# One pass over three projections in the opening of a gated cross-attention block

## The chip, the cores and the metric

One Trainium2 chip, 8 NeuronCores, one program on all of them. Every core works on 2 of the 16 batches; the cores exchange nothing. The metric is the device time in microseconds of the slowest core, from one launch.

## What is computed

The reference, cut to what matters here (D = 512, 16 heads of 64, 16 batches of 512 rows, all float32):

```python
def block(x, ctx):
    q, k, v = layernorm(x) @ Wq, ctx @ Wk, ctx @ Wv          # 512 -> 1024, 16 heads of 64
    s = einsum('bhqd,bhkd->bhqk', q, k) / sqrt(64)
    s = where(abs(i - j) > 128, -inf, s)                     # a band of 128 keys either side
    x = x + tanh(g_xattn) * (softmax(s) @ v) @ Wo
    n = layernorm(x); p = shift_down_one_row(n)
    r = sigmoid((mu_r * n + (1 - mu_r) * p) @ W_r.T)
    k2 = relu((mu_k * n + (1 - mu_k) * p) @ W_k.T) ** 2
    return x + tanh(g_ffn) * r * (k2 @ W_v.T)
```

## The kernel before

**Every float32 product is three matmuls.** A matrix is split into a high half (ACT rounds it to the PE's fp32r type, `chunk_hi`, L788) and a low half (the matrix less its high half, on DVE, L921, or on POOL, L1135, both called `chunk_lo`). A product is high·high, high·low and low·high (`PRODUCTS`, L30), accumulated in one PSUM bank of 128x512. The contraction of 512 goes in `DT` = 4 chunks of 128, so one 128x512 result is 12 matmuls.

**The work is a written-out list.** `PLAN` (L154) begins with `startup()` (L99 to L111). Each engine walks the same list and does its own share of every entry, in that order: for `split` ACT makes the high half and DVE or POOL the low half; for `job` PE fills a bank, ACT evicts the high half (`job_hi_part`, L795) and DVE the low half (`job_lo_part`, L929 for k, L932 otherwise); `stats` and `apply` are the layer norm of a tile of x on DVE (L937 to L947), with the reciprocal root on POOL (L1147). An engine that waits in one entry holds back all its later ones. PE only sees jobs in the opening: k of step 0, v of tiles 0 and 1, then in turn transposes of the normed x tiles (`turn_x`, L550) and v of tiles 2 and 3, and then k of step 1 (`job("k", 1)`), q of step 0 and so on.

**Loads.** The order of the `split` entries is also the order of the loads (`CHUNKS`, L156). SP issues them ahead, 256 KB each, into the ten slots of `first_stage` (L423): ctx chunk 0, Wk of pair 0, ctx chunks 1 to 3, then the four chunks of Wv, Wq, and on. Then come x, more weights, the second batch's ctx and x. After the k of step 0 is evicted, SP copies it to `k_twice` (`double_k`, L453), which the scores (L606) read.

**Who makes which low half** goes by position in that list (L162, L163): of the first 15 chunks those at positions 6, 8, 9, 10 and 12 are POOL's, the rest DVE's.

```python
BY_VECTOR = [c for n, c in enumerate(CHUNKS[:15]) if n not in (6, 8, 9, 10, 12)]
BY_POOL = [c for c in CHUNKS if c not in BY_VECTOR]
```

Before, positions 5 to 8 are Wv chunks 0 to 3, so POOL has Wv chunks 1 and 3.

**The first key projection** (`project_qk` with `first`, L559 to L573) waits before each matmul for just the half that it needs. **The value projection** (`project_v`, L579) of tile 0 waits per chunk for both halves (L585, L586). Banks go round four in the opening (`BANK_OF`, L213): k, v of tile 0 and v of tile 1 have one each.

Of the kernel before, what the change touches and what calls it, by code (L numbers as in the profile page):

```python
# [22 lines left out]
P = 128  # L23
# [5 lines left out]
HI, LO = 0, 1  # L29
PRODUCTS = ((HI, HI), (HI, LO), (LO, HI))  # L30
# [4 lines left out]
DT = 4  # L35
# [55 lines left out]
def split(*chunk):  # L91
    return ("split", chunk)


def job(*what, half=None):
    return ("job", what, half)


def startup():  # L99
    out = [split("ctx", 0, 0), split("k", 0)] + [split("ctx", 0, d) for d in range(1, DT)]  # L100
    out += [split("v", 0, d) for d in range(DT)]
    out += [job("k", 0), ("stats", 0, 0), job("v", 0, 0, 0), ("stats", 0, 1), ("apply", 0, 0), split("q", 0),
            job("v", 0, 0, 1), ("apply", 0, 1), ("stats", 0, 2), ("stats", 0, 3), split("k", 1),
            job("x", 0, 0), job("v", 0, 0, 2), ("apply", 0, 2), ("apply", 0, 3), split("ctx", 1, 0), job("x", 0, 1),
            job("v", 0, 0, 3), job("x", 0, 2), job("x", 0, 3), split("ctx", 1, 1), job("k", 1),
            split("ctx", 1, 2), job("q", 0), split("ctx", 1, 3), ("stats", 1, 0), split("q", 1), ("stats", 1, 1),
            job("v", 1, 0, 0), ("apply", 1, 0), ("stats", 1, 2), job("v", 1, 0, 1), ("apply", 1, 1), ("stats", 1, 3),
            job("q", 1), ("apply", 1, 2)]
    out += [("scores", 0, 0), job("x", 1, 0), ("apply", 1, 3), job("x", 1, 1), job("v", 1, 0, 2), ("scores", 0, 1),
            job("x", 1, 2), job("x", 1, 3), job("v", 1, 0, 3), ("scores", 0, 2)]  # L110
    return out  # L111
# [39 lines left out]
AFTER_STEPS = [("mr", 2), ("mr", 3)] + [("mv", d) for d in range(DT)]  # L151

PARTS_OF_PLAN = [startup()] + [one_step(s) for s in range(1, LAST + 2)]
PLAN = [u for part in PARTS_OF_PLAN for u in part]  # L154
JOBS = [u[1] for u in PLAN if u[0] == "job" and u[2] != 0]
CHUNKS = [u[1] for u in PLAN if u[0] == "split"] + AFTER_STEPS  # L156
# [50 lines left out]
def job_value(what):  # L207
    return JOBS.index(what) + 1
# [7 lines left out]
def weights_for(name, s):  # L216

    pair, b = STEPS[s]
    return (name, pair, "again") if b == 1 and pair >= AGAIN else (name, pair)
# [6 lines left out]
def program(nc, x, ctx_t, g_attn, g_mix, wq, wk, wv, wo, mix_w, mu_of, out):  # L226
# [4 lines left out]
    with ExitStack() as es:  # L231
# [6 lines left out]
        def at(name, offset, shape, dt=F32):  # L238
            return nc.alloc_sbuf_tensor_at(name, shape, dt, offset=base + offset)
# [4 lines left out]
        def sem(name):  # L244
            return es.enter_context(nc.semaphore(name))


        ctxT = [at(f"ctxT{b}", (16 * b) * KB, [P, 2, DT, N], F32R) for b in range(BATCHES)]
        xT = [at(f"xT{b}", (32 + 16 * b) * KB, [P, 2, DT, N], F32R) for b in range(BATCHES)]
        wqk = at("wqk", 64 * KB, [P, 2, 2, 2, DT, P], F32R)  # L250
        wv_p = at("wv_parts", 80 * KB, [P, 2, DT, 512], F32R)
        q_stack = at("q_stack", 96 * KB, [P, 2, 2, N], F32R)
        k_twice = at("k_twice", 104 * KB, [P, 2, 2, N], F32R)
        v = [at(f"v{b}", (112 + 16 * b) * KB, [P, TILES, VH, 2, HEAD], F32R) for b in range(BATCHES)]
# [69 lines left out]
        split_hi, split_by_vector, split_by_pool = sem("split_hi"), sem("split_by_vector"), sem("split_by_pool")  # L324
# [7 lines left out]
        job_full, job_hi, job_done = sem("job_full"), sem("job_hi"), sem("job_done")  # L332
# [17 lines left out]
        def split_done(chunk):  # L350
            if chunk in BY_VECTOR:
                return split_by_vector, BY_VECTOR.index(chunk) + 1
            return split_by_pool, BY_POOL.index(chunk) + 1
# [25 lines left out]
        def job_bank(what):  # L379
            return (job_ps + out_ps)[BANK_OF[JOBS.index(what)]]  # L380
# [157 lines left out]
        def _(pe):  # L538
            def bank_free(what):
                n = JOBS.index(what)  # L540
                before = [m for m in range(n) if BANK_OF[m] == BANK_OF[n]]
                if before:
                    pe.wait_ge(job_done, before[-1] + 1)

            def turn_x(what):
                _, b, t = what
                bank_free(what)
                pe.wait_ge(x_normed, TILES * b + t + 1)
                for d in range(DT):
                    last = pe.transpose(job_bank(what)[:, d * P:(d + 1) * P], xn_tile(b, t)[:, d * P:(d + 1) * P], ident[:, :])  # L550
                last.then_inc(job_full, 1)

            def project_qk(what, half):

                name, s = what
                pair, b = STEPS[s]
                bank = job_bank(what)
                src = xT[b] if name == "q" else ctxT[b]
                first = name == "k" and s == 0  # L559
                if half != 1:  # L560
                    bank_free(what)
                    if not first:
                        pe.wait_ge(*split_done(weights_for(name, s)))
                    if name == "q":
                        pe.wait_ge(job_done, job_value(("x", b, TILES - 1)))
                order = [(d, a, c) for d in range(DT) for a, c in PRODUCTS]
                count = len(order)
                for n in {None: range(count), 0: range(count // 2), 1: range(count // 2, count)}[half]:
                    d, a, c = order[n]
                    if first and (a, c) == (HI, HI):  # L570
                        pe.wait_ge(split_hi, max(CHUNKS.index(chunk) for chunk in (("ctx", b, d), weights_for(name, s))) + 1)
                    elif first:
                        pe.wait_ge(*split_done(("ctx", b, d) if c == LO else weights_for(name, s)))  # L573
                    last = pe.matmul(bank[:, :], wqk[:, pair % 2, "qk".index(name), a, d, :], src[:, c, d, :],  # L574
                                     start=n == 0, stop=n == count - 1)
                if half != 0:
                    last.then_inc(job_full, 1)

            def project_v(what):  # L579

                _, b, g, t = what
                bank_free(what)
                for d in range(DT):
                    if t == 0:
                        pe.wait_ge(*split_done(("v", g, d)))  # L585
                        pe.wait_ge(*split_done(("ctx", b, d)))  # L586
                    for a, c in PRODUCTS:
                        last = pe.matmul(job_bank(what)[:, :], ctxT[b][:, a, d, t * P:(t + 1) * P], wv_p[:, c, d, :],  # L588
                                         start=d == 0 and (a, c) == (HI, HI), stop=d == DT - 1 and (a, c) == (LO, HI))
                last.then_inc(job_full, 1)  # L590

            def scores(s, i):
                if (s, i) == (0, 0):
                    pe.wait_ge(other_rows_zero, 2)
                if i == 0:
                    pe.wait_ge(q_stacked, 64 * (s + 1))
                    pe.wait_ge(k_doubled, 64 * (s + 1))
                    pe.wait_ge(job_done, job_value(("k", s)))
                if TILES * s + i > 0:
                    pe.wait_ge(masked, 2 * (TILES * s + i))  # L600
                queries = slice(i * P, (i + 1) * P)
                keys = slice(KEYS_OF[i][0] * P, (KEYS_OF[i][-1] + 1) * P)
                n = len(KEYS_OF[i]) * P
                for h in range(2):

                    pe.matmul(score_ps[h][:, 0:n], q_stack[:, s % 2, h, queries], k_twice[:, s % 2, h, keys], start=True, stop=False)  # L606
                for h in range(2):

                    last = pe.matmul(score_ps[h][:, 0:n], q_stack[:, s % 2, h, queries], k_lo[:, s % 2, h, keys], start=False, stop=True)  # L609
                last.then_inc(scored, 1)  # L610
# [107 lines left out]
            for kind, *what in PLAN:  # L718
                if kind == "job":
                    which, half = what  # L720
                    if which[0] == "x":
                        turn_x(which)
                    elif which[0] == "v":
                        project_v(which)
                    else:
                        project_qk(which, half)
                elif kind == "scores":
                    scores(*what)
                elif kind == "turn":
                    turn_probs(*what)  # L730
                elif kind == "values":
                    times_v(*what)
                elif kind == "proj":
                    project_out(*what)
# [513 lines left out]
```

## Time and profile before

| | us |
|---|---|
| median of 3 runs | 385.75 (385.56 to 387.16) |
| the profiled execution, device time | 385.75 |
| its span on the slowest core (core 0) | 383.3 |
| spans of the eight cores | 380.9 to 383.3 |
| PE busy on core 0 | 369.9 (97% of the span) |

The profiled execution is the median run itself. Its device time is 2.45 us above the slowest core's span; sums below are made on the span and the 2.45 us are carried along. Times in rows are from the span's start on the core named.

### The profile page before, as it was taken

The numbers are of one execution on the slowest core, as the hardware profiler recorded it, in microseconds if no ns is written. First come the engines' busy times: TensorE is split into PE (matmuls) and PEld (weight loads), VectorE is DVE, ScalarE is ACT, GpSimd is POOL, SyncE is SP. The second block draws the span as 40 slices with busy tenths as digits, with TensorE's granted clock in tenths as the row PEclk, the third lists the DMA queues.
The fourth block names the chain that finished last, engine by engine and source line by source line (L and its number), as shares of the span: only waits on it lengthen the run. The fifth ranks groups of instructions, "written<-read, shape, count | busy, mean of one in ns | idle before, by whom it ended". The sixth has DMA issues, their size and how long they took to land.

```text
span 383.3 us, 6233 instructions; the slowest of 8 cores (380.9 to 383.3 us)
## 1 busy us (share of the span) xinstructions
PE 369.9 (97%) x1974; PEld 315.9 (82%) x1974; DVE 279.0 (73%) x685; ACT 235.3 (61%) x563; POOL 158.9 (41%) x220
## 2 busy tenths in 40 slices
PE   6799999999999999999999999899999999999996
PEld 4577887998989988888889988777877888888885
DVE  4686867877897779456388778775879997589514
ACT  4454467888788886565478887885755343733410
POOL 1342224365436553503224654685646636161000
PEclk9899999999999999999999999999999999999999
DMA  7964543446654566233335457555166100002002
GB/s 176 311 170 107 129 92 88 110 103 175 165 124 128 163 166 168 57 79 84 83 74 128 122 146 188 136 158 152 27 211 199 58 2 27 2 0 82 29 0 109
DMA packets 29423, 43.40 MB, mean 113 GB/s; under 512 B 4176, under 2 KB 10576, under 8 KB 29392
## 3 DMA queue, kind: packets, MB, share of 16 engines
q1 hardware_dynamic: 29392, 43.01, 42.3%
q8 instruction: 16, 0.26, 0.3%
q14 instruction: 15, 0.12, 0.1%
HBM read 20.98 MB, written 5.24 MB: 68 GB/s over the span
## 4 chain that ended last, share of the span: by engine, by line
PE 81%; DVE 7%; ACT 3%; DMA 3%; POOL 3%; issue 2%; SPq 1%; DVEq 0%; POOLq 0%
PE job L574 18%; PE job L661 11%; PE score L669 9%; PE out L669 8%; PE job L588 8%; PE out L643 8%; PE tr L620 7%; PE score L606 4%; PE score L609 4%; PE out L588 2%; DMA first_stage<-wv 2%; DVE probs L957 2%; ACT probs L802 1%; DVE pT L970 1%; PE tr L681 1%
## 5 line engine op out<-in xcount | busy, mean ns | idle before, releaser
L1154 POOL TENSOR_SCALAR probs<-probs,inv_sums 128x256 f32<-128x256 f32 (+1 forms) x128 | 67.8, 544 | 121.1 <-DVE inv_sums L964 121.1
L802 ACT ACTIVATE probs<-probs,neg_max 128x256 f32<-128x256 f32 (+1 forms) x128 | 70.8, 558 | 15.9 <-DVE neg_max L957 15.6
L970 DVE TENSOR_TENSOR pT<-tr,pT 128x512 fp32r<-128x512 f32 (+1 forms) x96 | 53.1, 594 | 10.0 <-ACT pT L814 8.6
L957 DVE CUSTOM_DVE_ANT_0 probs<-score,band 128x256 f32<-128x256 f32 (+1 forms) x128 | 57.1, 482 | 3.1 <-PE score L609 2.4
L814 ACT ACTIVATE pT<-tr 128x512 fp32r<-128x512 f32 (+1 forms) x96 | 45.1, 520 | 17.7 <-PE tr L620 17.3
L574 PE MATMUL job<-ctxT,wqk 128*128 128x512 f32 x192 | 53.5, 414 | 1.6 <-DVE xT L932 0.5
L574 PE MATMUL job<-xT,wqk 128*128 128x512 f32 x180 | 47.2, 399 | 0.0
L643 PE MATMUL out<-pT,v 128*128 128x256 f32 (+3 forms) x256 | 42.4, 308 | 0.8 <-issue 0.8
L620 PE MATMUL tr<-ident,probs 128*128 128x128 f32 x320 | 43.1, 273 | 0.0
L574 PEld LDWEIGHTS job<-ctxT,wqk 128*128 128x128 f32 x192 | 34.3, 192 | 9.5 <-DVE ctxT L921 1.1
L643 PEld LDWEIGHTS out<-pT,v 128*128 128x128 f32 (+1 forms) x256 | 36.1, 161 | 3.7 <-issue 1.0
L620 PEld LDWEIGHTS tr<-ident,probs 128*128 128x128 f32 x320 | 36.9, 141 | 2.5 <-DVE pT L970 0.2
L588 PE MATMUL job<-wv_parts,ctxT 128*128 128x512 f32 x144 | 36.9, 405 | 1.9 <-DVE wv_parts L921 1.6
L574 PEld LDWEIGHTS job<-xT,wqk 128*128 128x128 f32 x180 | 32.7, 188 | 5.5
L588 PEld LDWEIGHTS job<-wv_parts,ctxT 128*128 128x128 f32 x144 | 27.2, 193 | 8.4 <-DVE wv_parts L921 2.0
L606 PE MATMUL score<-k_twice,q_stack 128*128 128x256 f32 (+1 forms) x128 | 30.0, 316 | 2.3 <-DMA q_stack<-q_parts 1.2
L978 DVE TENSOR_TENSOR out_sb<-out,low_half 64x512 f32<-64x512 f32 x24 | 16.4, 684 | 19.0 <-ACT low_half L820 16.5
L609 PE MATMUL score<-k_lo,q_stack 128*128 128x256 f32 (+1 forms) x128 | 29.4, 311 | 0.0
L606 PEld LDWEIGHTS score<-k_twice,q_stack 128*128 128x128 f32 x128 | 22.6, 188 | 8.1 <-DVE neg_max L957 1.9
L802 ACT ACTIVATION_READ_ACCUMULATOR probs<-probs,neg_max 128x1 f32 x128 | 24.6, 192 | 0.0
L1135 POOL TENSOR_TENSOR wqk<-ring,wqk 128x512 fp32r<-128x512 f32 x18 | 23.4, 1298 | 2.6 <-ACT wqk L788 2.6
L929 DVE TENSOR_TENSOR k_lo<-job,k_hi 64x512 fp32r<-64x512 f32 x32 | 22.0, 687 | 3.0 <-ACT k_hi L795 2.8
(134 smaller groups left out, 630.5 us busy)
## 6 DMA issues: line engine op xcount, KB each, us to landing
k_twice<-k_hi SPq DMA_DIRECT2D x64, 128.0 KB, 3.3
q_stack<-q_parts SPq DMA_DIRECT2D x64, 128.0 KB, 2.3
heads<-out_sb SPq DMA_DIRECT2D x12, 256.0 KB, 4.2
heads_raw<-heads SPq DMA_DIRECT2D x8, 384.0 KB, 5.3
ring<-wk SPq DMA_DIRECT2D x9, 256.0 KB, 4.6
ring<-wq SPq DMA_DIRECT2D x9, 256.0 KB, 3.1
x<-x SPq DMA_DIRECT2D x8, 256.0 KB, 7.9
ring<-wo SPq DMA_DIRECT2D x8, 256.0 KB, 3.6
```

Source lines behind the costliest of these rows:

```text
L574: last = pe.matmul(bank[:, :], wqk[:, pair % 2, "qk".index(name), a, d, :], src[:, c, d, :], start=n == 0, stop=n == count - 1)
L588: last = pe.matmul(job_bank(what)[:, :], ctxT[b][:, a, d, t * P:(t + 1) * P], wv_p[:, c, d, :], start=d == 0 and (a, c) == (HI, HI), stop= ...
L606: pe.matmul(score_ps[h][:, 0:n], q_stack[:, s % 2, h, queries], k_twice[:, s % 2, h, keys], start=True, stop=False)
L609: last = pe.matmul(score_ps[h][:, 0:n], q_stack[:, s % 2, h, queries], k_lo[:, s % 2, h, keys], start=False, stop=True)
L620: last = pe.transpose(tr_ps[h][:, j * P:(j + 1) * P], probs[:, h, (first + j) * P:(first + j + 1) * P], ident[:, :])
L643: last = pe.matmul(to.rearrange("p (n m) -> p n m", m=P), left, pT[:, h, part, span, :], start=(part, k) == (HI, 0), stop=(part, k) == (LO ...
L669: last = pe.matmul(bank, left(a, i), right(c, i), start=i == 0 and (a, c) == (HI, HI), stop=i == DT - 1 and (a, c) == (LO, HI))
L802: act.activation(probs[:, h, score_span(i)], probs[:, h, score_span(i)], ACT.Exp, bias=neg_max[:, c:c + 1], scale=-1.0, accum_out=sums[:, ...
L814: act.activation(pT[:, h, HI, first:first + n, :], tr_ps[h][:, 0:n * P].rearrange("p (n m) -> p n m", m=P), ACT.Copy).then_inc(tr_hi, 1)
L957: nc.vector.tensor_tensor_reduce(out=probs[:, h, score_span(i)], in0=score_ps[h][:, 0:n], in1=band[:, at_key:at_key + n], scale=-(HEAD ** ...
L970: dve.tensor_tensor(pT[:, h, LO, first:first + n, :], tr_ps[h][:, 0:n * P].rearrange("p (n m) -> p n m", m=P), pT[:, h, HI, first:first + ...
L1154: pool.tensor_scalar(probs[:, h, score_span(i)], probs[:, h, score_span(i)], inv_sums[:, c:c + 1], 1.0, ALU.mult, ALU.mult).then_inc(norme ...
```

## The change

In the list the four Wv chunks are split, and so loaded, in turn with the ctx chunks: ctx 0, Wk, Wv 0, ctx 1, Wv 1, ctx 2, Wv 2, ctx 3, Wv 3. By position POOL then has Wv chunks 2 and 3, and DVE all else of these nine. On PE the jobs k of step 0 and v of tiles 0 and 1 become one stream, `project_first`: for each chunk of the contraction three matmuls for k, three for v of tile 0 and three for v of tile 1, each after a wait for the half that it needs. Each job tells that it is full at its last matmul. The other engines' shares of the three jobs stay where they are in the list, and the count of matmuls, splits and loads stays as it is.

```diff
@@ -97,8 +97,9 @@
 
 
 def startup():
-    out = [split("ctx", 0, 0), split("k", 0)] + [split("ctx", 0, d) for d in range(1, DT)]
-    out += [split("v", 0, d) for d in range(DT)]
+    out = [split("ctx", 0, 0), split("k", 0), split("v", 0, 0)]
+    for d in range(1, DT):
+        out += [split("ctx", 0, d), split("v", 0, d)]
     out += [job("k", 0), ("stats", 0, 0), job("v", 0, 0, 0), ("stats", 0, 1), ("apply", 0, 0), split("q", 0),
             job("v", 0, 0, 1), ("apply", 0, 1), ("stats", 0, 2), ("stats", 0, 3), split("k", 1),
             job("x", 0, 0), job("v", 0, 0, 2), ("apply", 0, 2), ("apply", 0, 3), split("ctx", 1, 0), job("x", 0, 1),
@@ -556,25 +557,43 @@
                 pair, b = STEPS[s]
                 bank = job_bank(what)
                 src = xT[b] if name == "q" else ctxT[b]
-                first = name == "k" and s == 0
                 if half != 1:
                     bank_free(what)
-                    if not first:
-                        pe.wait_ge(*split_done(weights_for(name, s)))
+                    pe.wait_ge(*split_done(weights_for(name, s)))
                     if name == "q":
                         pe.wait_ge(job_done, job_value(("x", b, TILES - 1)))
                 order = [(d, a, c) for d in range(DT) for a, c in PRODUCTS]
                 count = len(order)
                 for n in {None: range(count), 0: range(count // 2), 1: range(count // 2, count)}[half]:
                     d, a, c = order[n]
-                    if first and (a, c) == (HI, HI):
-                        pe.wait_ge(split_hi, max(CHUNKS.index(chunk) for chunk in (("ctx", b, d), weights_for(name, s))) + 1)
-                    elif first:
-                        pe.wait_ge(*split_done(("ctx", b, d) if c == LO else weights_for(name, s)))
                     last = pe.matmul(bank[:, :], wqk[:, pair % 2, "qk".index(name), a, d, :], src[:, c, d, :],
                                      start=n == 0, stop=n == count - 1)
                 if half != 0:
                     last.then_inc(job_full, 1)
+
+            def project_first():
+
+                jobs = (("k", 0), ("v", 0, 0, 0), ("v", 0, 0, 1))
+                for d in range(DT):
+                    for what in jobs:
+                        for a, c in PRODUCTS:
+                            if what == ("k", 0):
+                                weights, left, right = ("k", 0), wqk[:, 0, 1, a, d, :], ctxT[0][:, c, d, :]
+                                of_ctx, of_weights = c, a
+                            else:
+                                t = what[-1]
+                                weights, left, right = ("v", 0, d), ctxT[0][:, a, d, t * P:(t + 1) * P], wv_p[:, c, d, :]
+                                of_ctx, of_weights = a, c
+                            if (a, c) == (HI, HI):
+                                pe.wait_ge(split_hi, max(CHUNKS.index(chunk) for chunk in (("ctx", 0, d), weights)) + 1)
+                            elif of_ctx == LO:
+                                pe.wait_ge(*split_done(("ctx", 0, d)))
+                            else:
+                                pe.wait_ge(*split_done(weights))
+                            last = pe.matmul(job_bank(what)[:, :], left, right, start=d == 0 and (a, c) == (HI, HI),
+                                             stop=d == DT - 1 and (a, c) == (LO, HI))
+                        if d == DT - 1:
+                            last.then_inc(job_full, 1)
 
             def project_v(what):
 
@@ -718,7 +737,11 @@
             for kind, *what in PLAN:
                 if kind == "job":
                     which, half = what
-                    if which[0] == "x":
+                    if which == ("k", 0):
+                        project_first()
+                    elif which in (("v", 0, 0, 0), ("v", 0, 0, 1)):
+                        pass
+                    elif which[0] == "x":
                         turn_x(which)
                     elif which[0] == "v":
                         project_v(which)
```

## Rows read from the trace of the kernel before

**Rows 1.** The page's first line.
```profile
span 383.3 us, 6233 instructions; the slowest of 8 cores (380.9 to 383.3 us)
```
**Rows 2.** Windows of core 0, opening and rest: busy us and count by engine, PEclk, DMA.
```profile
0.00:28.50 28.50, 22.61 (x87) 16.39 (x87) 18.51 (x34) 13.05 (x22) 9.16 (x18) 0.94 0.81 220
28.50:383.30 354.80, 347.32 (x1888) 299.49 (x1888) 260.51 (x652) 222.23 (x542) 149.69 (x202) 1.00 0.40 105
```
**Rows 3.** Spans and mean granted clock of two cores.
```profile
core 0: 383.3 us, clock 0.995
...
core 4: 380.9 us, clock 1.000
```
**Rows 4.** Timeline, core 0, PE: start, us, group, [idle before <-releaser].
```profile
5.26 2.96 PE L574 MATMUL job<-ctxT,wqk 128*128 128x512 f32 x7 [0.35 <-ACT wqk L788]
...
12.53 0.98 PE L588 MATMUL job<-wv_parts,ctxT 128*128 128x512 f32 x3 [1.60 <-DVE wv_parts L921]
13.82 3.67 PE L588 MATMUL job<-wv_parts,ctxT 128*128 128x512 f32 x9 [0.31 <-POOL wv_parts L1135]
...
20.47 0.66 PE L550 MATMUL out<-ident,first_xn 128*128 128x128 f32 x4
...
28.49 2.79 PE L574 MATMUL job<-ctxT,wqk 128*128 128x512 f32 x11 [0.48 <-DVE xT L932]
```
**Rows 5.** Timeline, core 4, PE.
```profile
13.06 2.67 PE L588 MATMUL job<-wv_parts,ctxT 128*128 128x512 f32 x9 [1.24 <-POOL wv_parts L1135]
...
18.72 0.66 PE L550 MATMUL out<-ident,first_xn 128*128 128x128 f32 x4 [0.26 <-DVE first_xn L947]
...
26.74 3.02 PE L574 MATMUL job<-ctxT,wqk 128*128 128x512 f32 x12 [0.48 <-DVE xT L932]
```
**Rows 6.** Timeline, core 0, ACT.
```profile
8.78 0.63 ACT L788 ACTIVATE ctxT<-first_stage 128x512 fp32r<-128x512 f32 x1 [1.18 <-DMA first_stage<-ctx_t]
...
11.12 1.97 ACT L788 ACTIVATE wv_parts<-first_stage 128x512 fp32r<-128x512 f32 x3 [1.71 <-DMA first_stage<-wv]
...
13.43 0.63 ACT L788 ACTIVATE wv_parts<-first_stage 128x512 fp32r<-128x512 f32 x1 [0.34 <-DMA first_stage<-wv]
...
13.97 0.58 ACT L795 ACTIVATE k_hi<-job 128x512 fp32r<-128x512 f32 x1
```
**Rows 7.** Timeline, core 0, DVE.
```profile
11.79 0.69 DVE L921 TENSOR_TENSOR wv_parts<-first_stage,wv_parts 128x512 fp32r<-128x512 f32 x1 [1.65 <-ACT wv_parts L788]
...
14.58 1.39 DVE L929 TENSOR_TENSOR k_lo<-job,k_hi 64x512 fp32r<-64x512 f32 x2 [0.27 <-ACT k_hi L795]
...
16.00 0.69 DVE L937 BATCH_NORM_STATS2 stats<-x 128x6 f32<-128x512 f32 x1
...
18.15 0.69 DVE L932 TENSOR_TENSOR v<-job,v 128x512 fp32r<-128x512 f32 x1 [0.94 <-ACT v L795]
...
18.76 0.68 DVE L937 BATCH_NORM_STATS2 stats<-x 128x6 f32<-128x512 f32 x1
...
19.87 0.54 DVE L947 TENSOR_SCALAR first_xn<-x,mean_var,rstd 128x512 f32<-128x512 f32 x1
...
21.18 0.69 DVE L932 TENSOR_TENSOR v<-out,v 128x512 fp32r<-128x512 f32 x1 [0.77 <-ACT v L795]
```
**Rows 8.** Timeline, core 0, POOL.
```profile
12.48 1.28 POOL L1135 TENSOR_TENSOR wv_parts<-first_stage,wv_parts 128x512 fp32r<-128x512 f32 x1 [10.12 <-ACT wv_parts L788]
```
**Rows 9.** Timeline, core 0, SP's queue.
```profile
14.57 2.61 SPq L453 DMA_DIRECT2D k_twice<-k_hi  x4
```
**Rows 10.** Line L606 by source, core 0: ns min/median/max, first to last start.
```profile
L606 PE MATMUL score<-k_twice,q_stack x128: 277/333/442, 42.6 to 270.3; 128*128 128x256 f32 x64, 128*128 128x384 f32 x64
```
**Rows 11.** Windows of core 0; the columns as in Rows 2.
```profile
13.80:17.40 3.60, 3.58 (x10) 2.82 (x11) 2.92 (x6) 0.75 (x2) 1.43 (x2) 0.59 1.04 283
17.40:20.50 3.10, 3.10 (x14) 2.22 (x12) 2.08 (x5) 1.12 (x2) 0.92 (x2) 0.92 1.05 281
```
**Rows 12.** Timeline, core 7, PE.
```profile
7.69 4.51 PE L574 MATMUL job<-ctxT,wqk 128*128 128x512 f32 x9 [0.65 <-ACT ctxT L788]
```

## The prediction

> **What bounds the kernel now.** The page's first line gives the span to set the sums against, 383.3 us [rows 1]. Cut in two where the second key projection begins, at 28.5 us, the span shows two regimes [rows 2]. Behind the cut PE is busy 347.32 of 354.80 us: it is the bound, and little waits there to be won back. Ahead of it PE is busy 22.61 of 28.50 us: 5.9 us of waits, the only place that this change touches. So the question is when the second key projection starts.
>
> That its start sets the end can be read from two cores. Core 0 ends at 383.3 and core 4 at 380.9 [rows 3]. The second key projection starts at 28.49 on core 0 [rows 4] and at 26.74 on core 4 [rows 5]. From there to the end it is 354.8 and 354.2 us: of 1.75 us difference in the start all arrives at the end. I carry a shift of that start one for one to the time.
>
> **What sets that start.** On core 0 PE's waits in the opening are 1.60 us for the first Wv chunk and 0.31 for POOL's low half of the second, and 0.48 at the second key projection itself, for DVE [rows 4]. The first 1.60 us look like what the change fills: k is done at 12.53 - 1.60 = 10.93 and PE has nothing else. But who needs k at 10.93? ACT evicts it only at 13.97, right behind its split of the last Wv chunk at 13.43 [rows 6]: three idle us of k already. From there DVE is a chain with two waits in it [rows 7]: k's low half 14.58 to 16.00, statistics of x tile 0, a wait of 0.94 for v of tile 0 until 18.15, statistics of tile 1 at 18.76, the norm of tile 0 at 19.87, a wait of 0.77 for v of tile 1 until 21.18. The transposes of x tile 0 on PE start at 20.47, as soon as that norm is out [rows 4]. So DVE's order holds PE, and DVE's chain starts with **k**, not with v.
>
> **The change part by part.**
>
> *Loads.* Nine loads, the same sizes; only what lands in which place of the order changes. ACT's splits give the places on core 0 [rows 6]: place 4 at 8.78, places 5, 6 and 7 at 11.12, 11.79 and 12.45 (three splits in 1.97 us), place 8 at 13.43. ctx chunk 3 moves from place 4 to place 7, so k's last third can't be had before 12.45, where before it was there at 8.78. Wv 0 moves from place 5 to place 2, Wv 1 from 6 to 4; Wv 2 and Wv 3 move to 6 and stay in 8.
>
> *The PE stream to k's end.* Wv 2 is POOL's now, in place 6, where Wv 1 was POOL's before. POOL started that subtraction at 12.48 [rows 8] and PE was released at 13.82 [rows 4]; the place is the same, so I take 13.82 again. The wait is in v's second product of chunk 2, and PE goes in order: behind it stand five products of chunk 2 and only then k's three of chunk 3. Eleven matmuls took 2.79 us in the last of rows 4: 0.24 from start to start and 0.4 for the last one to end. So five take 13.82 to 15.02, and k is full at 15.02 + 2 x 0.24 + 0.4 = 15.9, five us later than before. The low half of ctx 3 (12.45 + 0.67 for ACT + 0.74 for DVE, as for Wv 0 from 11.12 over 11.79 [rows 7] to 12.53 [rows 4]) is there at 13.9 and is hidden. If nothing of POOL's held PE, k would still end at about 13.9 + 0.24 + 0.4 = 14.5: later than ACT's 13.97 either way.
>
> *DVE's chain.* ACT evicts k at 15.95 instead of 13.97; the low half on DVE follows 0.61 behind, as before (13.97 to 14.58), at 16.55. Then, by the durations of rows 7: k's low half 1.42, to 17.97; statistics 1.21 (16.00 to 18.15 - 0.94), to 19.18. v of tile 0 is full at about 16.65 and evicted by 17.3: the wait of 0.94 is gone. Its low half 0.61, to 19.79; statistics 1.11, to 20.90; the norm, and PE's transposes 0.60 behind its start, at **21.50**. They started at 20.47: +1.03. DVE then comes to v of tile 1 at 21.44 with no wait, 0.26 later than the 21.18. Of 1.71 us of waits removed, 1.97 us of late k have eaten all.
>
> *PE from there on.* From 20.47 to 28.49 PE ran the work between with the one wait of 0.48 [rows 4]: 7.54 us of work. 21.50 + 7.54 = 29.04, and DVE's chain, 0.26 late, is no longer what ends last. That is **+0.55**.
>
> *The gap.* v of tile 1 is full at about 17.4 (nine products from 15.02). PE then has nothing until 21.50: a gap of 4.1 us, with the transposes and v of tile 2 behind it. Before there was none at this point. What a gap does here is seen once in the trace: after the 1.60 us before 12.53, PE's granted clock reads 0.59 from 13.8 to 17.4 and 0.92 from 17.4 to 20.5 [rows 11]: 0.41 x 3.6 / 0.5 + 0.08 x 3.1 / 0.5 = 3.4 us at 1.2 GHz in place of 2.4. Nine matmuls took 3.67 us there [rows 4] and 2.67 on core 4, where that gap was 1.24 us and came in another place [rows 5]. Bounds for this gap: nothing, if the low stretch falls into the gap itself; 1.7 us for one such stretch filled with work (half of 3.4), 3.4 for two. I take **+2.0**: the gap is two and a half times as long as the one that cost this core 1.0 on nine matmuls, and the slowest of eight cores counts, so the worst case of eight.
>
> *What is free.* SP's four copies of k (issued 14.57 to 17.18 [rows 9]) come 2 us later, and with them the small loads queued behind; the scores that read them start at 42.6 [rows 10], 25 us on. POOL's reciprocal roots and its low half of the next Wk are 0.3 us later with DVE, ahead of 29.04. PE's added waits (36 where there were 20) cost by the rows nothing to perhaps 0.07 us each; most are ahead of 13.82, where PE waits for POOL anyway; taken as 0.
>
> *Sum.* +0.55 + 2.0 = +2.55 on the device time of 385.75, which is also the median of the runs: 388.3.
>
> *A rule against the stream's own speed.* On core 7 nine matmuls of the first key projection, which wait chunk by chunk, took 4.51 us [rows 12], 0.50 each: with the waits in them, the pace of 1.2 GHz (512 columns take 0.43), and core 0's first seven took 2.96 us [rows 4], 0.42 each. Core 0's later ones ran at 0.24. The Trainium skill (TensorE: Matmul & The Clock Gate, "HAM oscillation — how this bites in real kernels") says that where a chunk's matmuls are shorter than the wait for the next load, every chunk starts at the low clock. By the rows nine matmuls per chunk instead of three fill the waits better, and I leave the stream at 0.24 from 13.82 on; by the rule it stays at 0.43 there, and the sum is that of rival 3.
>
> **The rivals.** A change of 0.5% is 1.9 us, about what a measurement of this kernel can tell from none.
>
> 1. *Late k, no low clock.* All as above but the clock: +0.55, and some more for a core with later loads: 386.4. For it: a low stretch may fall into the gap. Against: on eight cores it would have to on each. Chance 0.21.
>
> 2. *The other side: faster.* The place is the 1.60 us gap before 12.53 and the low clock behind it. If the interleaved stream fills that gap on core 0, and k is not late, then core 0 runs as core 4 did, whose x transposes began at 18.72 [rows 5] and whose span is 2.4 us shorter [rows 3]: 383.3, beyond the 0.5%. It decides if k is evicted by about 14 and the transposes start before 18.7. Against: ctx 3 in place 7 is not on the chip before 12.45. Chance 0.05. Halfway, with k full at 14.5 because POOL does not hold PE, the chain gives 20.1 for the transposes and 27.7 for the second key projection: 384.9, no change that can be measured; chance 0.08.
>
> 3. *The stream itself runs low.* Eight matmuls from 13.82 to k's end at 0.43: 17.5 instead of 15.9, +1.6, and the gap behind is the same: 389.9. For it: rows 12. By the skill's rule above this would be the likeliest. Chance 0.10.
>
> That the change does not do what it says is no case here: order of loads, owners of low halves and order on PE all follow from the list.
>
> **How the numbers follow.** The forecast, late k and a low stretch behind the gap, has 0.56; its own range is +1.9 to +3.9, or 387.7 to 389.7. With rival 3 slower by over 0.5% gets 0.66; rivals 1 and the half of 2 are within 0.5%: 0.29; faster 0.05. The range from 386.0 to 390.3 takes in rival 1 below and rival 3 above and leaves out rival 2 and two low stretches on top of rival 3.
>
> **What would show it.** Right: ACT's k_hi at about 16 and behind the last split by two us; the wait of PE within the stream ended by POOL's wv_parts; no DVE wait for v of tiles 0 and 1; PE idle some 4 us before the transposes of x tile 0 at about 21.5; a granted clock under 1 in the windows right behind them; the second key projection at about 31 on the slowest core; its distance to the end still 354 to 355. Wrong: k_hi near 14; the transposes before 20.5; the clock at 1.00 from 21 to 28 on every core; or a later start that does not arrive at the end.

## The result, and the profile after

The changed kernel takes 390.87 us (median of 6 runs, 389.37 to 391.21) against 386.13 for the kernel before beside it (6 runs): a ratio of 1.011, 95% interval 1.0094 to 1.0127, or 3.6 to 4.9 us more. The forecast was 2.55 more, 388.3, with a range from 386.0 to 390.3. The direction was right, the size was not, and the median lies above the range. In e5, e5b and the first run of e6 too many executions fell in a slower state of the chip for a ratio; their profiles are from undisturbed executions and are used.

The profiled execution took 391.08 us. The first line of its page, and two cores of the view of all cores; core 3 is the earliest, core 0 the latest:

```profile
span 388.6 us, 6229 instructions; the slowest of 8 cores (385.0 to 388.6 us)
```

```profile
core 0: 388.6 us, clock 0.982
...
core 3: 385.0 us, clock 0.994
```

The timeline of core 0 (start, us, engine, group, idle before it and what ended that); it answers to [rows 4, 6, 7, 8]. L593 is the new stream, L607 the value projection, L569 the second key projection:

```profile
4.85 1.41 PE L593 MATMUL job<-ctxT,wqk 128*128 128x512 f32 x3
...
9.27 0.63 ACT L811 ACTIVATE wv_parts<-first_stage 128x512 fp32r<-128x512 f32 x1 [4.47 <-DMA first_stage<-wv]
...
9.95 1.95 PE L593 MATMUL job<-wv_parts,ctxT 128*128 128x512 f32 x3 [3.69 <-ACT wv_parts L811]
...
11.70 1.48 PE L593 MATMUL out<-wv_parts,ctxT 128*128 128x512 f32 x3
...
12.63 2.97 POOL L1158 TENSOR_TENSOR wv_parts<-first_stage,wv_parts 128x512 fp32r<-128x512 f32 x2 [10.27 <-ACT wv_parts L811]
...
15.54 1.12 PE L593 MATMUL out<-wv_parts,ctxT 128*128 128x512 f32 x3
...
17.18 0.84 PE L593 MATMUL job<-wv_parts,ctxT 128*128 128x512 f32 x3
...
18.54 0.84 PE L593 MATMUL job<-ctxT,wqk 128*128 128x512 f32 x3
...
19.42 0.60 ACT L818 ACTIVATE k_hi<-job 128x512 fp32r<-128x512 f32 x1 [5.49 <-PE job L593]
...
19.90 0.84 PE L593 MATMUL out<-wv_parts,ctxT 128*128 128x512 f32 x3
...
20.05 1.39 DVE L952 TENSOR_TENSOR k_lo<-job,k_hi 64x512 fp32r<-64x512 f32 x2 [5.59 <-ACT k_hi L818]
...
22.71 0.69 DVE L955 TENSOR_TENSOR v<-job,v 128x512 fp32r<-128x512 f32 x1
...
24.89 0.68 DVE L955 TENSOR_TENSOR v<-out,v 128x512 fp32r<-128x512 f32 x1
...
25.03 1.11 PE L551 MATMUL out<-ident,first_xn 128*128 128x128 f32 x4 [4.29 <-DVE first_xn L970]
...
25.80 4.84 PE L607 MATMUL job<-wv_parts,ctxT 128*128 128x512 f32 x12
...
34.46 2.75 PE L569 MATMUL job<-ctxT,wqk 128*128 128x512 f32 x11
```

Three things are to be seen. PE does k's three matmuls of chunk 0 and then stands 3.69 us for the first Wv chunk; from 9.95 it runs to the end of the stream at 20.7 without a wait, but for 0.4 us at the second product. k is evicted at 19.42, where it was 13.97. And of DVE's two waits for v [rows 7] none is left, but DVE waited 5.59 us for k instead.

The windows of core 0 (columns as in [rows 2]; PEclk is the granted clock) show PE's clock at its lower level (0.50, that is 1.2 GHz in place of 2.4) twice, under the stream and under v of tile 2:

```profile
9.30:16.10 6.80, 6.15 (x14) 4.55 (x15) 3.88 (x5) 4.37 (x7) 2.87 (x2) 0.50 1.02 336
16.10:19.50 3.40, 3.40 (x17) 2.80 (x16) 0.00 (x0) 0.08 (x1) 0.00 (x0) 1.00 0.98 320
20.80:25.00 4.20, 0.00 (x0) 0.00 (x0) 3.78 (x10) 1.42 (x3) 0.96 (x2) 0.75 0.70 170
25.00:29.80 4.80, 4.77 (x14) 3.91 (x15) 4.38 (x9) 0.60 (x1) 2.75 (x5) 0.50 0.06 10
```

From the second key projection to the end core 0 takes 388.6 - 34.46 = 354.1 us, where before it was 354.8 there and 354.2 on core 4 [rows 3 to 5]. All of the loss is ahead of it.

### The profile page after: what moved, and what is told of

Its sections match the earlier page's. It is cut to its first block, busy times and chain, and to the rows that moved or that the text cites. A ratio compares the mean times of both kernels' runs of the same rounds, so it can differ in the third digit from the quotient of the medians.

```text
span 388.6 us, 6229 instructions; the slowest of 8 cores (385.0 to 388.6 us)
## 1 busy us (share of the span) xinstructions
PE 371.6 (96%) x1974; PEld 318.3 (82%) x1974; DVE 279.2 (72%) x685; ACT 235.3 (61%) x563; POOL 159.1 (41%) x220
## 4 chain that ended last, share of the span: by engine, by line
PE 82%; DVE 7%; ACT 4%; POOL 2%; DMA 2%; issue 2%; SPq 0%; DVEq 0%; POOLq 0%
PE job L569 17%; PE job L680 10%; PE score L688 8%; PE job L607 8%; PE out L688 8%; PE out L662 8%; PE tr L639 7%; PE score L625 4%; PE score L628 4%; PE out L607 2%; DVE pT L993 2%; DMA first_stage<-wv 2%; DVE probs L980 2%; PE job L593 2%; ACT probs L825 1%
## 5 line engine op out<-in xcount | busy, mean ns | idle before, releaser
L825 ACT ACTIVATE probs<-probs,neg_max 128x256 f32<-128x256 f32 (+1 forms) x128 | 70.8, 558 | 16.2 <-DVE neg_max L980 15.8
L837 ACT ACTIVATE pT<-tr 128x512 fp32r<-128x512 f32 (+1 forms) x96 | 45.1, 520 | 16.9 <-PE tr L639 16.5
L569 PE MATMUL job<-ctxT,wqk 128*128 128x512 f32 x180 | 48.6, 406 | 0.0
L569 PE MATMUL job<-xT,wqk 128*128 128x512 f32 x180 | 47.2, 399 | 0.0
L569 PEld LDWEIGHTS job<-xT,wqk 128*128 128x128 f32 x180 | 32.8, 188 | 5.4
L569 PEld LDWEIGHTS job<-ctxT,wqk 128*128 128x128 f32 x180 | 31.6, 189 | 5.5 <-issue 0.3
L607 PE MATMUL job<-wv_parts,ctxT 128*128 128x512 f32 x132 | 34.1, 409 | 0.0
L607 PEld LDWEIGHTS job<-wv_parts,ctxT 128*128 128x128 f32 x132 | 25.7, 199 | 5.4
L628 PE MATMUL score<-k_lo,q_stack 128*128 128x256 f32 (+1 forms) x128 | 29.5, 311 | 0.0
L625 PEld LDWEIGHTS score<-k_twice,q_stack 128*128 128x128 f32 x128 | 22.6, 188 | 7.1 <-DVE neg_max L980 1.9
```

The source lines that it names most:

```text
L825: act.activation(probs[:, h, score_span(i)], probs[:, h, score_span(i)], ACT.Exp, bias=neg_max[:, c:c + 1], scale=-1.0, accum_out=sums[:, ...
L837: act.activation(pT[:, h, HI, first:first + n, :], tr_ps[h][:, 0:n * P].rearrange("p (n m) -> p n m", m=P), ACT.Copy).then_inc(tr_hi, 1)
```

## The experiments

One table first. Each number is the median over the eight cores' timelines of the profiled execution, times from the span's start: the landing of the third load (place 2; places count from 0), the start of ACT's eviction of k, the start of x tile 0's transposes, the start of the second key projection, the span. The distance of the last two was 354.0 to 355.7 on every core of every run.

| | place 2 | k evicted | transposes | second k | span | time, ratio to before (95%) |
|---|---|---|---|---|---|---|
| before | 6.95 | 13.8 | 19.8 | 27.8 | 382.1 | 1 |
| changed | 7.85 | 17.8 | 23.4 | 32.7 | 386.9 | 1.011 (1.0094 to 1.0127) |
| e1 k first, v paired | 6.55 | 13.9 | 20.7 | 29.1 | 383.8 | 1.0047 (1.0028 to 1.0066) |
| e2 new loads, old PE order | 7.75 | 15.5 | 21.9 | 30.0 | 384.2 | 1.0054 (1.0037 to 1.0071) |
| e3 Wv 2 on DVE | 7.8 | 17.0 | 22.6 | 31.4 | 385.8 | 1.0097 (1.0064 to 1.013) |
| e4 gap filled | 7.85 | 17.4 | 23.0 | 31.1 | 385.7 | 1.0084 (1.0056 to 1.0113) |
| e5b stream warm | 7.7 | 16.6 | 22.2 | 31.2 | 386.1 | no interval |
| e6b both filled | 7.85 | 16.5 | 22.3 | 30.2 | 384.8 | 1.007 (1.0055 to 1.0085) |
| e7 before, filled | 6.5 | 13.8 | 19.5 | 27.5 | 381.9 | 0.9978 (0.9967 to 0.999) |
| e8 stream without tile 1 | 7.75 | 15.9 | 21.5 | 29.8 | 384.3 | 1.0053 (1.0033 to 1.0072) |
| e9 ctx and k ahead | 6.45 | 15.9 | 21.5 | 31.0 | 385.2 | 1.0088 (1.0062 to 1.0115) |
| e10 Wv 0 early | 7.45 | 14.1 | 20.0 | 28.1 | 382.9 | one run, 386.44 |

The theory after the result: k is evicted late because in the new order 18 matmuls of v stand ahead of k's last three on PE, behind a load that lands late, at half the clock. The rivals: POOL's low half (the forecast), the loads alone, or the accumulation in several banks itself.

**e1, the pair alone.** Loads and k as before; v of tiles 0 and 1 go side by side behind k.

```diff
+            def project_v_pair():
+                for d in range(DT):
+                    pe.wait_ge(*split_done(("v", 0, d)))
+                    pe.wait_ge(*split_done(("ctx", 0, d)))
+                    for t in range(2):
...
```

> Loads and the k projection as before the change; only v of tiles 0 and 1 accumulate together, chunk by chunk, after k. Theory (k is late in the changed kernel because 18 matmuls of v stand ahead of its last three on PE): k_hi again at 13.5 to 14.3, DVE's two waits for v gone, x tile 0's transposes at 19 to 20, a PE gap of 2 to 3 us ahead of them; time within 2 us of the kernel before. Rival (accumulating several banks side by side is itself slow): matmuls of the pair over 0.3 us apart at full clock, and 2 us or more slower than before.

k was evicted at 13.6 to 14.1, as expected, and matmuls at the full clock stood 0.23 us apart. But one of DVE's two waits did not go: it waited 1.1 to 1.9 us for v of tile 0, which now ends only three matmuls ahead of the pair's last, and the transposes came no earlier than 20.4. Core 6, the latest of its profile; the first line is the pair's last group:

```profile
17.75 0.84 PE L586 MATMUL out<-wv_parts,ctxT 128*128 128x512 f32 x3
...
20.90 0.66 PE L550 MATMUL out<-ident,first_xn 128*128 128x128 f32 x4 [2.31 <-DVE first_xn L963]
```

Side by side is not slow in itself, but it delays the first of the two results and opens a gap of 2.3 us behind: +0.47%. The time was inside the 2 us expected; that both waits would go, and transposes at 19 to 20, was wrong.

**e2, the loads alone.** The list as in the changed kernel, PE's code as before.

```diff
-    out = [split("ctx", 0, 0), split("k", 0)] + [split("ctx", 0, d) for d in range(1, DT)]
-    out += [split("v", 0, d) for d in range(DT)]
+    out = [split("ctx", 0, 0), split("k", 0), split("v", 0, 0)]
+    for d in range(1, DT):
+        out += [split("ctx", 0, d), split("v", 0, d)]
```

> The changed kernel's order of loads and splits with PE's order of before (all of k, then v of tile 0, then v of tile 1). Theory (PE's order is the cost): k_hi at 14.4 to 15.4, since only ctx chunk 3 comes later; time 0.5 to 2 us over before. Rival (the order of loads is the cost): k_hi at 18 or later and most of the 4 us.

k was evicted at 15.2 to 16.2, a little later than expected, and the time is 0.54% over before. Core 5, the latest:

```profile
14.89 1.22 PE L575 MATMUL job<-ctxT,wqk 128*128 128x512 f32 x2 [0.18 <-DVE ctxT L922]
...
16.15 0.60 ACT L796 ACTIVATE k_hi<-job 128x512 fp32r<-128x512 f32 x1 [1.88 <-PE job L575]
```

PE's last two matmuls of k now wait for the low half of ctx chunk 3, which lands in place 7. So the loads alone cost 1.7 us of k on the median, and the changed kernel's 17.8 lies another 2.3 behind. PE's order is not the whole cost; with the old order on PE, the loads make nearly half of the lost time.

**e3, POOL's half.** `BY_VECTOR` without 6 among the excepted places, so that DVE makes the low half of Wv 2.

```diff
-BY_VECTOR = [c for n, c in enumerate(CHUNKS[:15]) if n not in (6, 8, 9, 10, 12)]
+BY_VECTOR = [c for n, c in enumerate(CHUNKS[:15]) if n not in (8, 9, 10, 12)]
```

> The changed kernel with the low half of Wv chunk 2 made by DVE in place of POOL. Theory (PE is behind with the stream, nobody waits for that half): time within 0.8 us of the changed kernel, k_hi as late. Rival (the forecast: PE waits for POOL's half): k_hi over 1 us earlier and the time 1 to 2 us shorter.

The ratio is 0.0013 under the changed kernel's, 0.5 us, far inside the intervals, as the theory has it; k came 0.8 earlier on the median, between the two expectations. The changed kernel's own trace decides it. POOL ended its first half some 1.3 us behind 12.63 (two took 2.97), at about 14, and PE came to the product that reads it at about 17.4, the second of the group at 17.18. The view of waits of that kernel, core 0, 4 to 22 us (who waited for whom: us in total, times, longest), names ACT and DVE alone for PE's matmuls and weight loads, and so do the other seven cores:

```profile
PEld job L593 <- ACT wv_parts L811: 4.1, 1, 4.1
PE job L593 <- ACT wv_parts L811: 3.7, 1, 3.7
PEld job L593 <- DVE wv_parts L944: 0.4, 1, 0.4
```

**e4, the gap.** 18 matmuls of the identity, which give no result, behind the stream.

```diff
                         project_first()
+                        for n in range(18):
+                            pe.matmul(tr_ps[0][:, 0:P], ident[:, :], ident[:, :], start=True, stop=True)
```

> The changed kernel with 18 matmuls of the identity into an unused bank behind the stream, some 3.9 us of work in the 4.3 us gap ahead of x tile 0's transposes; they add no result. Theory (the gap lowers the clock under v of tile 2): that v takes 2.9 us in place of 4.6 to 4.8, and the time is 1.4 to 2 us shorter than the changed kernel's. Rival (DVE ends last there whatever PE does): the same time, within 0.5 us.

Core 6, the latest:

```profile
24.33 0.66 PE L551 MATMUL out<-ident,first_xn 128*128 128x128 f32 x4 [0.27 <-DVE first_xn L972]
24.74 2.98 PE L607 MATMUL job<-wv_parts,ctxT 128*128 128x512 f32 x12
...
32.35 3.01 PE L569 MATMUL job<-ctxT,wqk 128*128 128x512 f32 x12 [0.48 <-DVE xT L957]
```

v of tile 2 took 2.98 or 2.99 us on all cores instead of 4.1 to 4.84, and from the transposes to the second key projection it was 8.02 us again. The ratio is 0.0026 under the changed kernel's, 1.0 us, less than the 1.4 to 2 expected; the two intervals overlap, but the chain in the trace is plain. It also shows why the gain is smaller than what v of tile 2 saves: at the full clock the wait of 0.48 for DVE ahead of the second key projection is back [rows 4, 5], which the slow PE of the changed kernel did not have.

**e5, the clock under the stream.** 6 such matmuls behind k's three of chunk 0, where PE waits for Wv 0. Two runs, e5 and e5b.

```diff
+                        if d == 0 and what == ("k", 0):
+                            for n in range(6):
+                                pe.matmul(tr_ps[0][:, 0:P], ident[:, :], ident[:, :], start=True, stop=True)
```

> The changed kernel with 6 matmuls of the identity, of no result, behind k's three of chunk 0, while PE waits for Wv chunk 0. Theory (the stream's low clock is a second part of k's lateness): most of the stream's matmuls at 0.23 us, k_hi at 15.3 to 17, against 16.5 to 19.4, and 1 to 2 us shorter than the changed kernel. Rival (arrivals hold the stream, not its pace): k_hi as in the changed kernel and the time within 0.6 us.

> The kernel of e5 once more, for a time beside undisturbed runs: in its profile k_hi stood at 15.9 to 17.0 and the spans ended at 384.5 to 386.5. Theory: 1 to 2 us shorter than the changed kernel, 388.5 to 390.

Core 3 of the second run, its latest:

```profile
9.47 1.57 PE L593 MATMUL job<-wv_parts,ctxT 128*128 128x512 f32 x3
...
11.58 0.85 PE L593 MATMUL job<-ctxT,wqk 128*128 128x512 f32 x3
...
16.55 0.60 ACT L821 ACTIVATE k_hi<-job 128x512 fp32r<-128x512 f32 x1 [2.37 <-PE job L593]
```

Groups of three take 0.85 from 11 us on; on the cores of the changed kernel they took 1.48 until 11.5 (core 3) to 15.5 (core 0). The gain is on the late cores: k is evicted at 14.9 to 17.0 (15.9 to 17.0 in the first run) where it was 16.5 to 19.4, and at 16.6 on the median (16.3), 1.2 to 1.4 us earlier. Two times of the second run, 389.18 and 389.94, are in the place expected, without an interval.

**e6, both.** The edits of e4 and e5 together.

> Both: the 6 matmuls of no result in the stream's first wait and the 18 in the gap ahead of x tile 0's transposes. Theory: the two low stretches are separate costs and add: 2.5 to 3.5 us shorter than the changed kernel, still 0.5 to 2 us over before, as k stays late by the matmuls of v ahead of it.

> The kernel of e6 once more, for a time beside undisturbed runs. Theory (the two low stretches add): 387.2 to 388.4, still over before by 1 to 2.3 us, which is then what late loads and matmuls of v ahead of k cost at full clock.

The second run, e6b, has a ratio of 1.007, 0.004 or 1.5 us under the changed kernel's, less than the 2.5 to 3.5 expected, and 2.7 us over before. Its own expected time, 387.2 to 388.4, was missed as well, by 0.3. Late loads and v ahead of k are the greater part of that rest, but not all of it: in the profile of e6b cores 4 to 7 read a granted clock of 0.81 from 22.3 to 29.5, and twelve matmuls took 3.42 us there, where cores 0 to 3 took 3.0. In the first run's profile no core shows this, and the second key projection stood at 29.8 on the median, 2.0 us behind before.

The first run shows one thing more, on core 0:

```profile
13.69 0.73 PE L593 MATMUL job<-wv_parts,ctxT 128*128 128x512 f32 x2 [0.15 <-POOL wv_parts L1163]
...
15.83 0.60 ACT L823 ACTIVATE k_hi<-job 128x512 fp32r<-128x512 f32 x1 [2.27 <-PE job L593]
```

With the stream at the full clock PE does come to POOL's low half too early, as forecast: it is released at 13.69 and k is evicted at 15.83, where the forecast had 13.82 and 15.95. In the profiles of e5 and e6, two each, 13 of 32 cores have such a wait, of PE or of its weight loads; on the changed kernel none has.

**e8, a dose.** v of tile 1 out of the stream, projected behind it as before: 9 matmuls fewer ahead of k's end.

```diff
-                jobs = (("k", 0), ("v", 0, 0, 0), ("v", 0, 0, 1))
+                jobs = (("k", 0), ("v", 0, 0, 0))
...
-                    elif which in (("v", 0, 0, 0), ("v", 0, 0, 1)):
+                    elif which == ("v", 0, 0, 0):
```

> The changed kernel with v of tile 1 taken out of the stream and projected after it, as before the change. Theory (what stands ahead of k's last matmuls sets its end): 9 matmuls fewer ahead of it, so k_hi 2 to 3.8 us earlier, at 14.5 to 16.3, the gap ahead of x tile 0's transposes under 2 us, and 2 to 3 us shorter than the changed kernel. Rival (loads set it): k_hi within 1 us of the changed kernel's.

k was evicted 1.9 us earlier on the median, a little less than expected, and the ratio is 0.0057 or 2.2 us under the changed kernel's, about that of e2. The gap, still 2.0 to 2.25, was longer than expected. Core 0, the latest:

```profile
16.70 0.60 ACT L818 ACTIVATE k_hi<-job 128x512 fp32r<-128x512 f32 x1 [2.52 <-PE job L593]
...
22.31 0.66 PE L551 MATMUL out<-ident,first_xn 128*128 128x128 f32 x4 [2.24 <-DVE first_xn L970]
```

**e9, ctx and k a chunk ahead.** Loads ctx 0, Wk, ctx 1, Wv 0, ctx 2, Wv 1, ctx 3, Wv 2, Wv 3; k a chunk ahead of v in the stream; POOL with Wv 2 and 3.

```diff
-                for d in range(DT):
+                for n in range(DT + 1):
                     for what in jobs:
+                        d = n if what == ("k", 0) else n - 1
+                        if not 0 <= d < DT:
+                            continue
```

> The changed kernel with ctx one chunk ahead of Wv in the loads (ctx 0, Wk, ctx 1, Wv 0, ctx 2, Wv 1, ctx 3, Wv 2, Wv 3), k one chunk ahead of v in the stream, POOL with the last two Wv chunks. Theory (Wv chunk 0 in place 2 holds PE, and 18 matmuls of v stand ahead of k's last three): 12 are left and PE has k of chunk 1 while it waits; k_hi at 14.8 to 16.5, time 387 to 389. Rival (pace alone): k_hi as in the changed kernel.

k at 14.4 to 17.0, 15.9 on the median, as expected, but the time, 389.34, was 0.3 past the end of the expected range, and its interval overlaps the changed kernel's: the gap ahead of the transposes was still 2.9 us on seven cores, and on five of them v of tile 2 took 4.15 to 5.46 us. Late k was eased; the low clock behind the gap stayed on those five.

**e10, Wv 0 early.** The kernel before, with only that load moved to place 2.

```diff
+    out = [split("ctx", 0, 0), split("k", 0), split("v", 0, 0)] + [split("ctx", 0, d) for d in range(1, DT)]
+    out += [split("v", 0, d) for d in range(1, DT)]
```

> The kernel before the change with only Wv chunk 0 moved in the loads, to the third place. In the changed kernel that place landed at 7.5 to 9.3 with Wv in it, before at 5.3 to 7.2 with ctx. Theory (a Wv chunk there lands later than a ctx chunk): 7 to 9.3 again, and places 3 and 4 at 8.3 to 10.5. Rival (chance, or the turns of ctx and Wv): 5 to 7.4.

Place 2 landed at 6.7 to 8.8, place 3 at 8.1 to 9.6, place 4 at 8.6 to 10.2. On core 6, the latest:

```profile
7.26 0.63 ACT L788 ACTIVATE wv_parts<-first_stage 128x512 fp32r<-128x512 f32 x1 [2.55 <-DMA first_stage<-wv]
8.99 1.28 ACT L788 ACTIVATE ctxT<-first_stage 128x512 fp32r<-128x512 f32 x2 [1.10 <-DMA first_stage<-ctx_t]
```

Four of the eight cores (6.7 to 7.2 in place 2) lie in the rival's range too, so this one run does not decide by itself. With ctx in place 2 (before, e1, e7, e9) the load landed at 4.9 to 7.7, with Wv there mostly at 7 to 9.3; on the medians, 6.4 to 7.0 against 7.4 to 7.9, it goes the same way in all runs.

**e7, the kernel before with PE kept busy.** 3 matmuls of no result behind k's three of chunk 0 and 5 behind k.

```diff
+                    if first and n == 2:
+                        for m in range(3):
+                            pe.matmul(tr_ps[0][:, 0:P], ident[:, :], ident[:, :], start=True, stop=True)
...
+                if first:
+                    for m in range(5):
+                        pe.matmul(tr_ps[0][:, 0:P], ident[:, :], ident[:, :], start=True, stop=True)
```

> The kernel before the change with 3 matmuls of no result behind k's three of chunk 0 and 5 behind all of k, where PE waits for loads. Theory (waits of PE in the opening cost through the clock): no low stretch behind 12 us on any core, the second key projection at 26.7 to 27.9 on all cores; 0.3 to 1 us faster than before. Rival: the added matmuls delay v of tile 0 and the time is the same or longer.

A ratio of 0.9978 (0.9967 to 0.999) to the kernel before, 0.85 us: faster than both kernels. Core 2, the latest of its profile, and its matmuls of v of tile 0, whose nine took 3.67 us on core 0 before [rows 4]:

```profile
13.37 0.97 PE L594 MATMUL job<-wv_parts,ctxT 128*128 128x512 f32 x3 [1.72 <-DVE wv_parts L927]
...
14.69 2.66 PE L594 MATMUL job<-wv_parts,ctxT 128*128 128x512 f32 x9 [0.35 <-POOL wv_parts L1141]
```

Seven cores began the second key projection at 26.55 to 27.61, the place expected; core 2 at 28.36, because its last Wv chunk landed at 14.0 where others had it by 13.3. So the two slow cores of before (0 and 3) were slow by the clock behind PE's 1.6 us wait. The wait alone does not do it: core 2 waited 1.72 us here, with added matmuls ahead of the wait, and its nine took 2.66. Eight matmuls of no result gave 0.2%.

## Why the prediction had the direction and not the size

Its steps, against core 0 of the changed kernel:

- **The second key projection sets the end, one for one.** Held: 354.1 us from there, on every core and in every experiment 354.0 to 355.7.
- **DVE's chain starts with k.** Held: from k's low half to the transposes it forecast 16.55 to 21.50, 4.95 us; 20.05 to 25.03 is 4.98. The waits for v went, as said.
- **PE is released at 13.82 by POOL's low half of Wv 2, and k is evicted at 15.95.** This is the step that failed. k came at 19.42, 3.5 us later than forecast, and PE did not wait for POOL. The step took the release time of the kernel before over to a PE that it never showed to be there: by then PE had to have done 22 matmuls of the stream, and on core 0 it had begun 11. No time was put on those 22: not the landing of Wv 0, which came at 9.25 on core 0, and not their pace, which was 0.43 us from 9.95 until about 16, at a granted clock of 0.50. An estimate from these rows: at 0.23 the 19 matmuls from 9.95 on, with the wait of 0.4 among them, bring PE to that product at 14.7; it came there at 17.4. So of the 3.6 us of lateness there 0.9 would stand at the full pace too, and 2.7 is the pace. Where the stream had the full clock the step came out: 13.69 and 15.83 on core 0 of e6.

  On the medians k was 4.0 us later than before, of which the forecast had 2.0. By differences of the runs 1.7 of the 4.0 is loads (e2) and the other 2.3 is matmuls of v ahead of k; 1.2 to 1.4 of these are the low clock (e5).
- **The gap is 4.1 us.** Held: 4.29 on all eight cores.
- **PE's work from the transposes on, and the low clock behind the gap.** Forecast 7.54 + 2.0 = 9.54 us; 25.03 to 34.46 is 9.43, and 8.68 to 9.42 on the other cores. e4 shows that the gap is the cause: with it filled, that stretch was 8.02. It is partly luck that the sum came out so near. The forecast struck the wait of 0.48 for DVE because the transposes came late; e4 has them late and the wait is there. It is the low clock that hid it, so the low clock cost 1.4 us on this core net of that wait, and rival 1, late k without low clock, was by e4 too low by 0.48.
- **Rival 3, the stream runs low,** had 0.10, and its mechanism came true with the gap's behind it. Its price of 1.6 us was too small for the same reason: it counted the low pace only from 13.82 on, for eight matmuls. The rule that stood beside it (the Trainium skill, TensorE: Matmul & The Clock Gate, "HAM oscillation — how this bites in real kernels") speaks of chunks shorter than the wait for the next load. The trace agrees at the start, where three matmuls take 1.41 us, PE then waits 3.69 and the granted clock behind it is 0.50; further on there were no waits, and the clock was low still until 16.1.
- **Rivals 1 and 2** fell: every core had low clock behind the gap (v of tile 2 took 4.1 us or more), and k was later than ctx chunk 3 alone makes it (15.5 in e2).
- **The added waits of PE, put at nothing.** Held: at the full clock, with a wait ahead of each, the stream's matmuls stood 0.23 us apart.

So of the sum's two terms +2.0 came out (1.9 on core 0, 9.43 less 7.54), and the first, +0.55 for a k that comes 2 us late, was mis-sized: with k 5.45 us late it measured 25.03 + 7.54 - 28.49 = 4.1.

## What to carry to other kernels

A chunk-wise interleaving starts each product when its first chunk is there, but all of them end together at the last chunk; where the engines behind take the results one by one, in order, the first result is what counts, and here it came 4 us later. Before taking a release time over from a trace, count what the moved engine must have done by then and at which clock. And a wait on PE can be paid twice: once as a wait, and once in the clock behind it. It was on cores 0 and 3 of the kernel before and not on core 4, which waited 1.24 us [rows 5]; a few matmuls of no result ahead of the waits gave 0.2% here.

## What the runs showed of the hardware that was not expected

- The clock stayed low under work without a gap: in the changed kernel's core 0 matmuls ran one behind the other from 11.3 to about 16 at 0.43 us, and then at 0.23 with nothing else changed; on the other cores the rise came between 11.5 and about 15. With six matmuls of the identity ahead of the stream it came before 12 on every core (e5, e5b).
- Loads of one size do not land alike: with a Wv chunk in place 2 that load landed on the median 0.5 (e10, one run) to 0.9 us later than a ctx chunk there before, and places 3 and 4 behind it by 0.9 to 1.7, while place 7 was level (12.4 to 12.8). Why is open.
